# One VectorE instruction over both PSUM banks for the maximum and the subtraction of an attention unit

**Profiler page.** The page is one execution under the profiler, slowest core; times in us unless marked ns, Lnnn a source line. Parts: engine busy times, 40 slices in busy tenths (PEclk is TensorE's granted clock), DMA queues, the critical chain, the costliest instruction groups (busy, mean ns, idle before and its releaser), DMA issues.

```text
span 404.1 us, 8199 instructions
## 1 busy us (share of the span) xinstructions
PE 359.3 (89%) x2862; PEld 343.9 (85%) x2862; DVE 260.4 (64%) x618; ACT 192.9 (48%) x411; POOL 162.5 (40%) x165
## 2 busy tenths in 40 slices
PE   2077789998999999999999999999999999978782
PEld 2066789987999999999999999999999999977771
DVE  3058454686478956885688667884689566923574
ACT  2037236444735482648354745465545834470240
POOL 4204175006700493029502870079006920393051
PEclk9999579999999999999999999999999999998898
DMA  7940204011300214020402041102311110010001
GB/s 274 370 148 2 58 14 145 2 27 36 122 35 10 52 34 149 0 57 28 155 0 57 0 136 48 30 27 70 113 17 41 38 40 2 2 34 10 0 0 54
DMA packets 25652, 24.58 MB, mean 61 GB/s; under 512 B 16896, under 2 KB 18464, under 8 KB 25248
## 3 DMA queue, kind: packets, MB, share of 16 engines
q1 hardware_dynamic: 25344, 23.73, 20.0%
q10 hardware_dynamic: 288, 0.59, 0.4%
HBM read 18.42 MB, written 2.10 MB: 51 GB/s over the span
## 4 chain that ended last, share of the span: by engine, by line
issue 38%; PE 24%; POOL 23%; DVE 7%; DMA 3%; ACT 2%; SPq 2%; POOLq 1%; DVEq 0%; ACTq 0%
PE ring L374 9%; POOL h_s L1180 7%; POOL x_res L1192 4%; PE p_v L425 3%; POOL rstd L1186 2%; POOL x_res L1194 2%; POOL o_n L1192 2%; PE p_s L374 2%; DMA k_bd<-k_s 2%; PE p_t L412 2%; POOL x_n L1217 2%; POOL ctx_s L1229 2%; PE p_s L394 2%; POOL v_bd L1174 1%; DVE xhat L843 1%
## 5 line engine op out<-in xcount | busy, mean ns | idle before, releaser
L794 DVE TENSOR_REDUCE neg_max<-p_s 128x4 f32<-128x308 f32 x128 | 58.5, 476 | 57.7 <-PE p_s L398 53.7
L1184 POOL TENSOR_TENSOR var_eps<-mean_var,eps 128x2 f32<-128x2 f32 x23 | 4.5, 195 | 191.0 <-DVE mean_var L828 149.1
L1021 ACT ACTIVATE prob_t<-p_t 128x640 f32<-128x640 f32 x64 | 45.3, 708 | 71.1 <-PE p_t L413 70.7
L425 PE MATMUL p_v<-v_bd,prob_t 128*128 128x34 f32 x512 | 64.0, 270 | 1.8 <-ACT prob_t L1021 1.8
L425 PEld LDWEIGHTS p_v<-v_bd,prob_t 128*128 128x128 f32 x512 | 62.5, 191 | 3.3 <-ACT prob_t L1021 2.6
L1011 ACT ACTIVATE prob<-diff 128x512 f32<-128x512 f32 x64 | 40.9, 640 | 43.3 <-DVE diff L801 42.8
L801 DVE TENSOR_TENSOR diff<-p_s,neg_max 128x308 f32<-128x308 f32 x128 | 54.7, 469 | 0.1
L374 PE MATMUL ring<-w_s,h_s 128*128 128x256 f32 x384 | 51.6, 290 | 3.3 <-POOL h_s L1180 2.9
L394 PE MATMUL p_s<-m_bias,ident_b 128*128 128x308 bf16 x128 | 39.3, 307 | 17.0 <-DMA k_bd<-k_s 14.1
L374 PEld LDWEIGHTS ring<-w_s,h_s 128*128 128x128 f32 x384 | 47.6, 194 | 5.8 <-POOL h_s L1180 5.8
L374 PE MATMUL ring<-xn_s,w_s 128*128 128x256 f32 x384 | 49.6, 285 | 0.0
(11 more groups left out here) (101 smaller groups left out, 643.1 us busy)
## 6 DMA issues: line engine op xcount, KB each, us to landing
ctx_t<-in_ctx_t SPq DMA_DIRECT2D x16, 256.0 KB, 3.9
x_t<-in_x_t SPq DMA_DIRECT2D x7, 512.0 KB, 3.6
k_bd<-k_s SPq DMA_DIRECT2D x64, 38.5 KB, 2.2
ctx_ab<-in_ctx_ab SPq DMA_DIRECT2D x8, 256.0 KB, 4.0
w<-in_w SPq DMA_DIRECT2D x2, 1024.0 KB, 7.7
x_n<-in_x_n SPq DMA_DIRECT2D x8, 256.0 KB, 2.9
out<-o_n SPq DMA_DIRECT2D x7, 256.0 KB, 2.0
k_bd<-k_s SPq DMA_DIRECT2D x64, 19.2 KB, 1.9
```

The source lines that it names most:

```text
L425: pe.matmul(pv_all[:, half * PAIRS + j, :], prob_t[:, j * P:(j + 1) * P], v_bd[layer][:, 0, half * PAIRS + j, :], start=(half == 0 and j = ...
L794: dve.tensor_reduce(neg_max[:, n * BH:(n + 1) * BH], four[:, n], AX_X, ALU.max, negate=True)\
L1021: act.activation(prob_t[:], pt_flat, ACT.Copy).then_inc(prob_t_ready[layer], 1)
```

**Old kernel.**

| | before |
|---|---|
| median of 3 runs | 408.43 us (408.04 to 408.78) |
| profiled execution | 406.19 us, span 404.1 us |
| TensorE matmul busy | 359.3 us (89%) |
| TensorE weight load busy | 343.9 us (85%) |
| VectorE busy | 260.4 us (64%), 618 instructions |
| ScalarE busy | 192.9 us (48%) |
| GpSimd busy | 162.5 us (40%) |
| chain that ended last | issue 38%, PE 24%, POOL 23%, DVE 7% |

**Task.**

```python
def attention(x, ctx, mask):          # per head, width 16
    scores = einsum('bqhd,bkhd->bhqk', q, k)      # 256 x 77 per head
    scores = where(masked, -big, scores)
    p = softmax(scores * scale, axis=-1)
    return einsum('bhqk,bkhd->bqhd', p, v)
# layer 0: scale 1/16, W_k, W_q, W_v of 16 x 16 shared by the heads
x1 = layernorm(attention0 @ w_out + b_out + x, g1, beta1)
x2 = layernorm(relu(x1 @ w_ff1 + b_ff1) @ w_ff2 + b_ff2 + x1, g2, beta2)
# layer 1: scale 1/4, full 256 x 256 projections
out = layernorm(attention1 @ W_O.T + x2, gamma, beta)
```

**Change tried.** VectorE's maximum and its subtraction run once per unit over both banks (128 x 616 elements) where they ran once per bank (128 x 308). The semaphores for both count units where they counted banks: VectorE waits for the scores of the second bank before the maximum, and TensorE waits for the whole subtraction of the unit before, once, ahead of the first bank's scores. ScalarE's exponential waits for the same event as before.

```diff
--- before.py
+++ after.py
@@ -385,10 +385,9 @@
                     pe.wait_ge(q_b_ready, nth(b, EC, half))
                 if u == 0:
                     pe.wait_ge(k_bd_moved[layer], 16 * HH * b + 16 * HH)
+                if before is not None:
+                    pe.wait_ge(diff_ready[before[0]], nth(before[1], UNITS, before[2]))
                 for n in range(BANKS):
-
-                    if before is not None:
-                        pe.wait_ge(diff_ready[before[0]], nth(before[1], UNITS * BANKS, before[2] * BANKS + n))
                     o = p_s[:, n, 0:BH * KEYS]
                     bias = m_bias[layer][:, qt if layer else 0, :].unsqueeze(1).to_broadcast((P, BH, KEYS))
                     pe.matmul(o, ident_b[:], bias, start=True, stop=False)
@@ -789,18 +788,16 @@
             def shifted(layer, b, u, before):
 
                 four = p_s[:, :, 0:BH * KEYS].rearrange("p n (h k) -> p n h k", h=BH)
-                for n in range(BANKS):
-                    dve.wait_ge(scores_mm[layer], nth(b, UNITS * BANKS, u * BANKS + n))
-                    dve.tensor_reduce(neg_max[:, n * BH:(n + 1) * BH], four[:, n], AX_X, ALU.max, negate=True)\
-                       .then_inc(max_ready[layer], 1)
+                dve.wait_ge(scores_mm[layer], nth(b, UNITS * BANKS, u * BANKS + BANKS - 1))
+                dve.tensor_reduce(neg_max[:].rearrange("p (n h) -> p n h", n=BANKS), four, AX_X, ALU.max, negate=True)\
+                   .then_inc(max_ready[layer], 1)
 
                 if before is not None:
                     dve.wait_ge(prob_ready[before[0]], nth(before[1], UNITS, before[2]))
-                for n in range(BANKS):
-                    dve.wait_ge(max_ready[layer], nth(b, UNITS * BANKS, u * BANKS + n))
-                    dve.tensor_tensor(diff[:, n * BH:(n + 1) * BH], four[:, n],
-                                      neg_max[:, n * BH:(n + 1) * BH].unsqueeze(2).to_broadcast((P, BH, KEYS)), ALU.add)\
-                       .then_inc(diff_ready[layer], 1)
+                dve.wait_ge(max_ready[layer], nth(b, UNITS, u))
+                dve.tensor_tensor(diff[:].rearrange("p (n h) k -> p n h k", n=BANKS), four,
+                                  neg_max[:].rearrange("p (n h) -> p n h", n=BANKS).unsqueeze(3).to_broadcast((P, BANKS, BH, KEYS)),
+                                  ALU.add).then_inc(diff_ready[layer], 1)
 
             def normalise(layer, b, qt):
 
@@ -1004,7 +1001,7 @@
         @block.scalar
         def _(act):
             def exponential(layer, b, u, before):
-                act.wait_ge(diff_ready[layer], nth(b, UNITS * BANKS, u * BANKS + 1))
+                act.wait_ge(diff_ready[layer], nth(b, UNITS, u))
 
                 if before is not None:
                     act.wait_ge(turned_mm[before[0]], nth(before[1], UNITS, before[2]))
```

**Predicted.** The prediction took TensorE, busy for 89% of the span, to bound the kernel. It summed 408.4 + 3.9 (turns) + 0.7 (last turn) + 0.4 (fill) = 413.4 us, range 410.3 to 415.8 us.

**Effect.** Run time went up by 1.8%.

| | before | after |
|---|---|---|
| median | 408.49 us (408.04 to 408.78, 4 runs) | 415.44 us (414.10 to 416.49, 4 runs) |
| ratio | 1 | 1.0178, 95% interval 1.0144 to 1.0212 |
| profiled execution, span | 406.19, 404.1 us | 414.10, 412.2 us |
| VectorE busy, instructions | 260.4 us, 618 | 257.7 us, 490 |
| TensorE matmul busy | 359.3 us (89%) | 362.7 us (88%) |

The kernel became slower by 7.0 us. The rows that answer to the earlier trace rows stand in the timeline of the kernel after, one turn at 223 us and the last turn at 391 us. Line 393 is line 394 of before, 792 is 794, 798 is 801.

What follows compares the result with a forecast made beforehand.

Steps and rivals of the forecast that it cites:

- its 3.9 us: In the turns of the loop: net loss of 0.55 us per turn, 3.9 us in 7 turns.
- TensorE's stall ahead of the eighth unit's scores: After each turn's seventh unit: TensorE waits for the whole subtraction, scores start at 221.72 not 220.98, a 0.74 us stall.
- a wait for GpSimd would absorb: TensorE already loses 3.3 us in seven turns to GpSimd's chain; part of that, say 0.2 us, absorbs the new stall.
- The prediction's strongest other way: GpSimd's chain sets each turn, VectorE's statistics come no later, 408.2 us; chances 0.03 faster, 0.06 within 0.2%.
- had them 0.4 us later: VectorE's statistics, from which GpSimd's chain starts, slip by only 0.4 us.
- VectorE saves 0.1 us per unit: On VectorE: paired maxima and subtractions fill about 1.7 us, merged ones 0.78 us each; some 0.1 us saved, off the path.
- 0.4 us for the fill: In the fill, where score and maximum alternate: 0.4 us added, as loads and weight splitting mostly set its length.
- For the end it added 0.7 us: In the last turn, where TensorE already waits for the first subtraction (383.83 us): 0.7 us added.
- one place without other matmuls between two units' scores: Seventh unit of each turn: the only place without slack to cover the added waits; in most units other matmuls lie between.

**Why the prediction was right, and where its path was wrong.**

**Forecast: slower, 413.4 us, 410.3 to 415.8 us. Measured 415.44 us (408.49 us before), ratio 1.0178 (1.0144 to 1.0212).** The sign and the range held; the size was 4.9 us where 7.0 us came. That the time fell into the range is in part luck. Of the 7.4 us between the profiles 1.5 us lie ahead of the first scores, where the prediction had nothing. The turns hold 4.3 us against its 3.9 us, but a steady turn grew by 0.42 us and not by 0.55 us, and the first two by 2.0 us together.

**The main cause.** Most of the loss, 4.3 of the 7.4 us between the profiles, lies in the turns of the loop. In the steady loop a turn holds eight attention units, and the maximum of the seventh now waits for the scores of the second bank. VectorE used to work on the first bank while TensorE filled the second. Counted from the start of that unit's scores, the maximum starts at 1.34 us where it started at 0.84 us, the subtraction ends at 2.97 us where it ended at 2.59 us, and GpSimd's first long pass, which waits for VectorE's statistics behind it, starts at 6.24 us where it started at 5.86 us. The rows before and after (timeline; the unit's scores, the statistics, GpSimd's pass):

```profile
218.72 0.30 PE L394 MATMUL p_s<-m_bias,ident_b 128*128 128x308 bf16 x1
...
223.33 0.25 DVE L828 BATCH_NORM_AGGREGATE mean_var<-stats 128x2 f32<-128x6 f32 x2
...
224.58 1.29 POOL L1192 TENSOR_TENSOR x_res<-xhat,rows 128x512 f32<-128x512 f32 x1
```

```profile
223.32 0.30 PE L393 MATMUL p_s<-m_bias,ident_b 128*128 128x308 bf16 x1
...
228.31 0.25 DVE L825 BATCH_NORM_AGGREGATE mean_var<-stats 128x2 f32<-128x6 f32 x2
...
229.56 1.27 POOL L1189 TENSOR_TENSOR x_res<-xhat,rows 128x512 f32<-128x512 f32 x1
```

The turn grew by the same 0.4 us, from 42.58 to 43.00 us. With the maximum alone merged GpSimd's pass starts 0.45 us later and the turn is 43.09 us; with the subtraction alone 0.13 us and 42.72 us; with only TensorE's wait moved to the second bank's subtraction not later at all (5.85 us) and 42.57 us; with the change undone in the seventh unit alone 0.00 us and 42.68 us. With only the seventh unit of each turn merged (8 of 64 units, the merged instructions adding 2 to their semaphores) it starts 0.55 us later and the turn is 43.12 us. One kernel departs from this: with all units but the seventh merged in that way the pass starts as before, yet the turn is 42.93 us, with the sixth unit's scores 3.32 us after the fifth's instead of 3.0 us. So the chain through the seventh unit is shown for 0.3 of the 0.4 us of the full change; where the other 0.1 us arises was not found. From the fifth unit of the execution to the 60th that makes 290.03 us before, 294.29 us with the full change, 294.15 us with the maximum alone, 291.91 us with the subtraction alone and 290.57 us with the wait alone.

**The step that failed: the path of the loss.** The prediction took TensorE's stall ahead of the eighth unit's scores, 0.74 us a turn, less 0.2 us that a wait for GpSimd would absorb, so 0.55 us. The delay's size was right: those scores start 3.03 us after the seventh unit's instead of 2.26 us. But a stall of TensorE does not add up to the turn there: with only TensorE's wait moved they started 0.38 us later, and the turn was no longer. Before, TensorE waited at the second feed-forward matrix for the lower halves of the hidden layer, which GpSimd makes, and the stall is taken out of that wait. Per turn, 0.77 us of delay came with a turn longer by only 0.42 us, so 0.35 us was absorbed where the prediction had 0.2 us. In the waits of 142 to 320 us, a little over four turns, before and with the full change:

```profile
PEld ring L374 <- POOL h_s L1180: 2.4, 8, 0.4
```

```profile
PEld p_s L393 <- DVE diff L798: 3.2, 4, 0.8
...
PEld ring L374 <- POOL h_s L1177: 0.8, 4, 0.2
```

TensorE still waits for GpSimd with the full change, 0.2 us a turn, so the chain from VectorE over GpSimd to TensorE sets the turn, and its start came 0.38 us later. The prediction's strongest other way, that GpSimd's chain sets each turn, was thus true. Its conclusion, that the time would stay, was not, because there VectorE was to hand over its statistics no later. The forecast itself had them 0.4 us later, but used this only to take 0.2 us off TensorE's stall.

**"VectorE saves 0.1 us per unit": not so.** One instruction over 616 columns took 800 ns, where the prediction estimated 780 ns. Yet two over 308 columns, 469 ns each, filled only 0.85 us when nothing held them up, as the second starts before the first ends. From the start of the maximum to the end of the subtraction, with both banks ready, it was 1.62 us before (224.07 to 225.69 us, 4 instructions) and 1.61 us after (229.38 to 231.00 us, the next unit's row at 230.20 us with 0.80 us). VectorE's busy time fell by 2.7 us in all, 0.04 us per unit, off the path. The Trainium skill (VectorE: DVE Perf Modes, section "The TRN2 errata — SBUF-src ops pay a fixed extra latency per instruction") gives (N + 151)/0.96 ns for an fp32 `tensor_tensor`, which makes an estimate of 799 and 478 ns. Here 800 and 469 ns were measured, so the formula holds within 2% for one instruction, while the trace shows that a pair fills 0.85 us and not twice 469 ns.

**Fill, first turns and end: mis-sized.** The prediction added 0.4 us for the fill. From the scores of the first attention unit to those of the fourth, where scores, maximum and subtraction alternate without other work, it was 7.50 and 8.49 us in two profiles before and 9.21 us after, but the fill as a whole, to the fifth unit's scores, came to 36.41 us against 35.63 and 37.14 us: no loss shows there. TensorE's wait for VectorE ahead of the transposition of the attention output shrank from 3.55 us to 0.90 us, so the fill had room for it; why is not shown. For the end it added 0.7 us. The four last units' scores spread over 9.31 us instead of 7.64 us, as two stalls (0.41 and 1.25 us) stand there where one of 0.41 us stood. It had also counted the first two turns like the steady ones; they grew by 1.2 and 0.8 us. The prediction saw one place without other matmuls between two units' scores, the seventh unit of a turn. The first turn has a second one, its fifth unit, where the profile before shows a stall already and the one after a longer one:

```profile
84.58 0.29 PE L394 MATMUL p_s<-m_bias,ident_b 128*128 128x308 bf16 x1 [0.61 <-DVE diff L801]
```

```profile
88.54 0.29 PE L393 MATMUL p_s<-m_bias,ident_b 128*128 128x308 bf16 x1 [1.45 <-DVE diff L798]
```

With the change undone in the seventh unit this stall of 1.45 us stands, the first turn takes 43.83 us (43.79 us with the full change, 42.57 us before), and the second is back at 41.96 us (42.81 and 42.01 us). So the first turn's loss comes from other units than the seventh, and the second turn's from the seventh.

**What stays open.** In nine profiles of changed kernels the first unit's scores start at 24.1 to 25.6 us, in two of the kernel before at 22.6 and 23.3 us, although even the kernel that differs only in one wait of TensorE is among the late ones. In each of the eleven profiles they start 0.14 us after the last of its key transfers (into `k_bd`) has landed, so transfers set this stretch. Their issues vary (one issue takes 1.50 us with the full change that takes 0.44 us before). Whether these 1.5 us belong to the change or are scatter was not settled. Nor do whole times separate the parts: with the maximum alone merged the ratio was 1.0167, with the subtraction alone 1.0176, intervals of 0.5% either way. That the maximum is the costly half is shown for the turns, not for fill and end. With the seventh unit undone the whole kernel still took 414.01 us (1.0146), so the chain that sets the steady turn is the largest part found and not the whole loss.

**What to carry to other kernels.**

Two instructions on one bank each are a pipeline with the engine that fills the banks. Before merging them, find the places where the consumer waits for the first bank and add the second bank's fill time to whatever hangs on the result, in this kernel 0.4 us on a chain over three engines. A stall of the busiest engine need not lengthen the loop if a chain through a neighbour sets its length, as here, where 0.38 us of it left the turn unchanged; a kernel in which that one wait is moved tells it. Merging a pair that already overlaps saves little: here 0.04 us per unit for two pairs.

**What the runs showed of the hardware that was not expected.**

- A merged maximum that added 2 to its semaphore had its wait split off as an instruction of its own: 64 of 21 to 50 ns in the trace, 1 in the full change, where it adds 1. With the maximum alone, the two forms give turns of 43.12 and 43.09 us. For the subtraction alone the increment made no such difference (64 with 2, 62 with 1, and 62 in the kernel before). Where both were merged, the wait ahead of the subtraction stood alone in 56 of 56 units with increments by 2 and in 22 of 64 by 1, and the gap from maximum to subtraction was 0.14 us and 0.03 us. Change one thing in an experiment, the way of counting included.
- The granted clock of the last 17 to 20 us differs from kernel to kernel. The rows are stretches by engine with the granted clock last but two; the first is of the kernel before, the second of the one with TensorE's wait alone. 66 matmuls take 8.64 us at 0.91 in the one and 12.15 us at 0.61 in the other, of the full 2.4 GHz, the mean of a stretch that runs partly at 1.2 GHz, and the stretch is 2.5 us longer. In the 5 us ahead of it the clock was full in both (1.00). So ends of single profiles can't be compared to a microsecond.

```profile
386.65:404.10 17.45, 8.64 (x66) 7.43 (x63) 10.05 (x26) 4.19 (x9) 7.53 (x10) 0.91 0.09 31
```

```profile
390.94:410.90 19.96, 12.15 (x66) 10.73 (x63) 10.05 (x26) 4.20 (x9) 7.53 (x10) 0.61 0.08 27
```
